# A causal mask written into PSUM by ScalarE instead of multiplied in by TensorE

### What is the reference?

```python
h = _layernorm(x) * (1 + ca) + sa
c_q, c_kv = h @ W_dq, h @ W_dkv
Q, K, V = heads(c_q @ W_uq), heads(c_kv @ W_uk), heads(c_kv @ W_uv)
scores = jnp.einsum('bqhd,bkhd->bhqk', Q, K) / math.sqrt(D_K)
scores = jnp.where(causal, scores, -jnp.inf)
out = jnp.einsum('bhqk,bkhd->bqhd', softmax(scores), V)
x = x + ga * (out @ W_o)
h = _layernorm(x) * (1 + cb) + sb
x = x + gb * ((h @ W1.T + b1) @ W2.T + b2)      # W1, W2, b1, b2 of the batch
```

### Which lines change?

Before each masked step but the first of a group, ScalarE writes the mask into the first 128 of the step's columns in PSUM, for two heads at a time, after both exps of the step before. TensorE waits for this, and its score product accumulates on it; the columns that are not masked become a second product that overwrites. The first step of each group keeps its mask product. `columns` counts mask columns in the first step alone, so the maxima are dealt out a little differently.

```diff
+    def mask_ahead(n):
+        qh, kb = steps[n]
+        return n > 0 and kb // QB == qh
+
+    def masks_upto(step, pair):
+        rounds, n = divmod(step, NST)
+        return 2 * (rounds * sum(map(mask_ahead, range(NST))) + sum(map(mask_ahead, range(n)))) + pair + 1
...
-        attention = GH * (width + diagonal * P) + 4 * width
+        attention = GH * (width + (slot % NST == 0) * P) + 4 * width
...
                         nc.scalar.activation(prob[:, n % 2, 2 * pair:2 * pair + 2, q0:NQ],
                                              st[:, pair, :, q0:NQ], ACT.Exp, scale=SCALE).then_inc(s["exped"], 1)
+                    if mask_ahead((n + 1) % NST):
+                        next_q0 = steps[n + 1][1] * P - steps[n + 1][0] * NQ
+                        for pair in range(2):
+                            act.wait_ge(s["exped"], step * 2 + pair + 1 + 2)
+                            nc.scalar.activation(st[:, pair, :, next_q0:next_q0 + P],
+                                                 mask_kq[:].rearrange("p (o q) -> p o q", o=1).broadcast_to([P, 2, P]),
+                                                 ACT.Identity).then_inc(s["mask_put"], 1)
...
-                pe.wait_ge(s["exped"], (b * NSL + slot) * 2 + pair + 1)
+                if mask_ahead(n):
+                    pe.wait_ge(s["mask_put"], masks_upto(b * NSL + slot, pair))
+                else:
+                    pe.wait_ge(s["exped"], (b * NSL + slot) * 2 + pair + 1)
                 for j in range(2):
                     h = g * GH + pair * 2 + j
+                    keys, queries = ks[:, h, kb * P:(kb + 1) * P], qs[:, h, qh * NQ + q0:(qh + 1) * NQ]
+                    if mask_ahead(n):
+                        last = mm(st[:, pair, j, q0:q0 + P], keys, queries[:, 0:P], start=False, stop=True,
+                                  skip_group_check=True)
+                        if q0 + P < NQ:
+                            last = mm(st[:, pair, j, q0 + P:NQ], keys, queries[:, P:NQ - q0], start=True, stop=True,
+                                      skip_group_check=True)
+                        continue
                     diagonal = kb // QB == qh
                     if diagonal:
                         mm(st[:, pair, j, q0:q0 + P], ident_b[:], mask_kq[:],
                            start=True, stop=False, skip_group_check=True)
-                    last = mm(st[:, pair, j, q0:NQ], ks[:, h, kb * P:(kb + 1) * P],
-                              qs[:, h, qh * NQ + q0:(qh + 1) * NQ], start=not diagonal, stop=True,
+                    last = mm(st[:, pair, j, q0:NQ], keys, queries, start=not diagonal, stop=True,
                               skip_group_check=True)
```

More of the change, by code:

```diff
@@ L311, in build @@
                  "scratch_ready scalar_took vector_took max_scores max_taken m_final m_split_step m_loaded "
-                 "scores exped probs_used u_taken sums_loaded inv_ready inv_stored inv_loaded "
+                 "scores mask_put exped probs_used u_taken sums_loaded inv_ready inv_stored inv_loaded "
                  "attn_normed wo_gated x1_biased bias_summed bias_ready out_stored").split()
```

### What did one profiled run look like?

The page is one execution under the profiler, slowest core; times in us unless marked ns, Lnnn a source line. Parts: engine busy times, 40 slices in busy tenths (PEclk is TensorE's granted clock), DMA queues, the critical chain, the costliest instruction groups (busy, mean ns, idle before and its releaser), DMA issues.

```text
span 1393.3 us, 25005 instructions
## 1 busy us (share of the span) xinstructions
PE 1306.3 (94%) x8744; PEld 639.0 (46%) x8744; DVE 1016.9 (73%) x3176; ACT 821.0 (59%) x1226; POOL 322.5 (23%) x307
## 2 busy tenths in 40 slices
PE   5679989999999999999999999999999999999996
PEld 4124335443554445544454435544355444544455
DVE  3777767876877778777787767787778777878724
ACT  4127756667547576566666665475755667645660
POOL 1300520126001360016301251013600145010202
PEclk9679989999999999999999999999999999999999
DMA  4770386508662195614665077631866238550141
GB/s 107 171 122 32 86 154 132 120 2 152 148 150 71 51 165 126 141 40 99 141 150 103 29 135 165 130 93 41 158 142 123 59 77 146 122 117 32 18 125 43
DMA packets 100220, 146.80 MB, mean 105 GB/s; under 512 B 18051, under 2 KB 55619, under 8 KB 100095
## 3 DMA queue, kind: packets, MB, share of 16 engines
q1 hardware_dynamic: 100095, 145.20, 49.1%
HBM read 101.26 MB, written 34.62 MB: 98 GB/s over the span
## 4 chain that ended last, share of the span: by engine, by line
PE 70%; DVE 15%; ACT 5%; issue 4%; DMA 2%; SPq 2%; POOL 1%; ACTq 0%; DVEq 0%; POOLq 0%
PE u L1332 16%; PE sm L1299 15%; PE st L1316 13%; DVE sm L949 5%; PE sm L1230 4%; PE sm L1272 4%; PE sm L1251 4%; PE sm L1277 4%; PE st L1314 3%; DVE mx L953 3%; PE sm L1227 2%; PE sm L1223 2%; PE sm L1234 2%; ACT prob L847 1%; ACT xn L824 1%
## 5 line engine op out<-in xcount | busy, mean ns | idle before, releaser
L847 ACT ACTIVATE prob<-st 128x1024 f32<-128x1024 f32 (+3 forms) x768 | 584.8, 811 | 324.1 <-PE st L1316 321.0
L949 DVE CUSTOM_DVE_ANT_0 sm<-sm,mask_qk 128x128 f32<-128x128 f32 (+3 forms) x1024 | 480.7, 513 | 166.8 <-PE sm L1299 162.9
L1299 PE MATMUL sm<-ks,qs 96*128 96x512 bf16 (+3 forms) x1536 | 451.6, 337 | 27.4 <-DVE mx L949 10.4
L1316 PE MATMUL st<-qs,ks 99*128 99x512 bf16 (+3 forms) x1536 | 408.5, 329 | 1.8 <-ACT prob L847 1.1
L953 DVE TENSOR_REDUCE mx<-sm 128x1 f32<-128x512 f32 x512 | 333.2, 685 | 56.9 <-PE sm L1299 54.5
L1332 PE MATMUL u<-prob,vs 128*32 128x512 f32 (+3 forms) x3072 | 328.7, 501 | 8.7 <-ACT us L835 8.3
L1299 PEld LDWEIGHTS sm<-ks,qs 96*128 96x128 bf16 x1536 | 139.7, 98 | 296.1 <-issue 80.0
L1314 PE MATMUL st<-mask_kq,ident_b 128*128 128x128 bf16 x1024 | 205.7, 221 | 17.1 <-DMA qs<-mrow 12.1
L1316 PEld LDWEIGHTS st<-qs,ks 99*128 99x128 bf16 x1536 | 148.5, 99 | 120.9 <-ACT prob L847 20.2
L688 POOL TENSOR_TENSOR rstd<-var,half 128x8 f32<-128x8 f32 x15 | 24.6, 1642 | 591.7 <-DVE var L934 591.7
L949 DVE DVE_READ_ACCUMULATOR2_ANT mx<- 128x1 f32 x1024 | 142.6, 139 | 0.0
(11 more groups left out here) (139 smaller groups left out, 998.7 us busy)
## 6 DMA issues: line engine op xcount, KB each, us to landing
qs<-parts_scratch SPq DMA_DIRECT2D x186, 128.0 KB, 4.7
ks<-parts_scratch SPq DMA_DIRECT2D x186, 128.0 KB, 7.3
parts_scratch<-parts SPq DMA_DIRECT2D x30, 768.0 KB, 5.9
w<-L_ffn_W_dram SPq DMA_DIRECT2D x16, 1024.0 KB, 5.4
uc<-us SPq DMA_DIRECT2D x124, 64.0 KB, 2.4
xa<-L_attn_x_dram SPq DMA_DIRECT2D x7, 1024.0 KB, 5.7
w<-L_attn_x_dram SPq DMA_DIRECT2D x7, 1024.0 KB, 6.2
w<-inv_scratch SPq DMA_DIRECT2D x14, 512.0 KB
```

What stands on the lines that cost most here:

```text
L847: nc.scalar.activation(prob[:, n % 2, 2 * pair:2 * pair + 2, q0:NQ], st[:, pair, :, q0:NQ], ACT.Exp, scale=SCALE).then_inc(s["exped"], 1)
L949: last = nc.vector.tensor_tensor_reduce(out=scores, in0=scores, in1=mask_qk[:, NQ - w:NQ], scale=1.0, scalar=LOWEST, op0=ALU.add, op1=ALU. ...
L1299: last = mm(bank[:, j * w:(j + 1) * w], qs[0:ROWS, h, qb * P:(qb + 1) * P], ks[0:ROWS, h, k0:k0 + w], start=True, stop=True)
L1316: last = mm(st[:, pair, j, q0:NQ], ks[:, h, kb * P:(kb + 1) * P], qs[:, h, qh * NQ + q0:(qh + 1) * NQ], start=not diagonal, stop=True, ski ...
```

### What were the times without the change?

| | before |
|---|---|
| median of 3 runs | 1393.76 us (1392.14 to 1395.7) |
| profiled execution, its own time | 1394.97 us |
| its span in the trace | 1393.3 us |
| mean granted TensorE clock | 0.971 |
| TensorE busy | 1306.3 us, 94% |
| VectorE busy | 1016.9 us, 73% |
| ScalarE busy | 821.0 us, 59% |
| GpSimd busy | 322.5 us, 23% |

### What was predicted before the run?

TensorE was taken to set the pace, busy 94% of the span with 70% of the chain. 37 - 15 - 13 = 9 us gained, from 1393.8 to about 1386 us, range 1368 to 1408 us.

### Did it help?

The edit hardly moved the run time (+0.21%).

| | before | after |
|---|---|---|
| median of 20 runs each | 1393.84 us | 1396.7 us |
| ratio, 95% interval | | 1.0021 (1.0011 to 1.003) |
| profiled execution, its own time | 1394.97 us | 1399.28 us |
| its span in the trace | 1393.3 us | 1396.6 us |
| mean granted TensorE clock | 0.971 | 0.968 |

The kernel became slower by 0.2%, about 3 us, where about 9 us of gain were forecast. The page of the changed kernel: busy times, then the chain that ended last.

What follows compares the result with a forecast made beforehand.

Steps and rivals of the forecast that it cites:

- 37 us of gross gain: Mask products leaving TensorE in 224 of 256 masked steps: seven eighths of the mask line's about 42 us, 37 us gained.
- 15 us where ScalarE has no idle time: Early in each batch's attention, three pairs of mask writes push everything by up to 1.9 us a batch, about 15 us.
- 13 us of longer hand-offs: Scores wait for both exps and a mask write, not one exp: 0.2 us lost at some eight steps a batch.
- The pace of the mask product: At a masked step's start each mask product takes 0.055 us of TensorE, about 0.22 us for four heads.
- The step that failed: Mask line has 3% of the chain, about 42 us; seven eighths of that, 37 us, was taken as gross gain.
- The eight: Steps a batch with exps 512 elements wide, where a 0.93 us ScalarE gap must hold 0.64 us of mask writes.
- My other way: Longer loop stalls TensorE 0.2 us in nearly all 224 steps, plus 15 us: about 1415 us; slower by over 0.3%: 0.28.

### Why was the prediction wrong?

The prediction was 37 us of gross gain, minus 15 us where ScalarE has no idle time, minus 13 us of longer hand-offs: 9 us faster. The kernel became about 3 us slower (ratio 1.0021, 1.0011 to 1.003). A batch has 48 steps, counted from 0; 28 of them, 224 in the eight batches, got the change.

**The main cause.** Taking the mask products off TensorE is worth only about 19 us, and ScalarE's writes cost about 22 us. With no mask at all in the 224 changed steps, the kernel took 0.9866 (0.9818 to 0.9914) of the time before, which is all that the change could gain. With ScalarE writing the mask into a tile that nobody reads it took 0.9956 (0.9938 to 0.9973), so about 12.5 us (5 to 20) go to ScalarE's time. The remaining 0.65 points up to 1.0021, 9 us (6 to 12), come from making the scores wait for the mask. So -18.7 + 12.5 + 9 = +3 us; the three are distances along one row of kernels and must add up to the outcome.

**The pace of the mask product was right, its worth was not.** That the product holds the array for 0.055 us (and a 512-column score 0.22 us, from 712.21 to the next product at 712.43 us in the kernel before), and that splitting a score into its first 128 columns and the rest costs nothing, came as read: where TensorE paced a step (steps 32 and 44 of a batch), the step became 0.23 us shorter without the four products. Had it been so in all 224 steps, the gain would have been 49 us.

**The step that failed: 3% of the chain, 42 us, seven eighths of it, 37 us.** I took the mask line's share of the chain that ended last for what its removal would give back. The measured gain was 18.7 us, 12 to 25 us in the interval. The share is at best an upper bound, because when a link is taken out the next longest path takes over. In the steps 8 to 10 of each batch the product had been on TensorE while ScalarE was late anyway: without any mask they take 2.79, 2.37 and 2.93 us against 2.79, 2.37 and 2.89 us before. Three steps at 0.22 us in eight batches are 5 us of the missing 18. That VectorE, which takes row maxima out of the same three PSUM banks that TensorE's next products need, hid the rest was tested: with maxima over half of the columns the kernel became 30 us faster, but taking the mask products away was still worth only 21 us (17 to 25); in two steps of a batch, 6 and 46, VectorE hid about 4 us in all. Where the rest of the 13 us went isn't settled. The traces only show that TensorE's weight loads wait longer for others when the product is gone, and part of that is not the product's doing. The waits of weight loads (us in total, times, longest) before:

```profile
PEld sm L1299 <- DVE mx L949: 69.8, 122, 1.6
...
PEld st L1314 <- ACT prob L847: 19.9, 31, 0.8
PEld sm L1299 <- ACT parts L806: 19.8, 35, 0.9
```

without any mask in the changed steps:

```profile
PEld sm L1309 <- DVE mx L959: 81.5, 157, 1.6
...
PEld st L1325 <- ACT prob L857: 32.3, 48, 1.7
PEld sm L1309 <- ACT parts L816: 27.9, 42, 1.0
```

and in the kernel before with only the new dealing of the maxima, which the kernel without masks shares:

```profile
PEld sm L1299 <- DVE mx L949: 75.1, 130, 1.6
...
PEld st L1314 <- ACT prob L847: 27.6, 40, 1.5
PEld sm L1299 <- ACT parts L806: 23.8, 35, 1.0
```

The loads of the maxima wait 12 us longer for VectorE and 8 us longer for ScalarE to empty a bank of a side task, those of the masked steps' scores 12 us longer for the exps. But 5, 4 and 8 us of that come with the dealing alone. Part of such a wait lies under running products, so these don't add up to a time.

**Where ScalarE has no idle time: right.** Forecast was up to 1.9 us a batch, 15 us in all. With the mask product kept in the four masked steps 8 to 11 of each batch the kernel took 0.9926 (0.99 to 0.9952), 13.2 us (9 to 17) below the changed one. There ScalarE runs exps, mask, normalising and exps end to end, each pair of writes adds 0.61 us, and TensorE waited up to 1.87 us for a mask. With the mask written where nobody reads it, steps 8 to 10 alone took 1.5 us a batch more than without writes, 12 us.

**The longer hand-off: about the right size, only in part where it was forecast.** Forecast were 0.2 us in eight steps a batch, 13 us. Between the kernel that writes the mask beside and the changed one lie 9 us (6 to 12). The eight are the steps behind which a mask write must fit ahead of exps 512 elements wide. In four of them, 21, 25, 33 and 45, the step grew by 0.25, 0.27, 0.36 and 0.13 us, in the other four by nothing, and steps 26 and 46 gave 0.28 and 0.12 us back: 0.61 us a batch, 5 us. The other 4 us were in no term. In five of the first seven batches of the profiled execution TensorE's granted clock fell to half in steps 8 to 12, for 23.8 us in all; 20.4 us of that came right behind a wait of 1.7 to 1.9 us for a mask. Step 10 took 3.7 to 5.0 us in these batches, and 3.21 us in the two others, exactly what it takes where the mask is written beside: 4 us over the seven. In the kernel before, the clock fell nowhere in these steps of the first seven batches; with the mask written beside it did so once. My other way, 60 us of cost against 37 us of gain, had the size of both wrong.

**The new dealing of the maxima** wasn't in the sum, and rightly so: on its own it gave 0.9991 (0.9976 to 1.0007).

### What carries over to other kernels?

The share of an instruction in the chain of waits bounds what its removal can give; here 42 us on the chain, 37 us of them taken away, were worth 19 us. Before work moves to an engine with idle time on average, look for the stretch in which that engine has none: leaving 32 of the 224 steps as they were gave back 13 us and turned a loss of 0.2% into a gain of 0.7%. And price the wait apart from the work: the writes cost 12.5 us as work and 9 us more because the next products waited for them. Look at the granted clock behind the longest of these waits, batch by batch, as a median over batches can hide it or look like a longer hand-off.

### What did the runs show of the hardware?

ScalarE's mask write into PSUM, 128x256 elements from bf16 to f32, took 394 ns; the same copy into SBUF (as bf16) took 421 ns. The group of instructions in the kernel that writes it beside:

```profile
L866 ACT ACTIVATE spare<-mask_kq 128x256 bf16<-128x256 bf16 x448 | 162.8, 421 | 0.0
```

The Trainium skill, "ScalarE: Activation LUTs", section "Step-by-step: what each stage is for", says that PSUM is the quicker target for a ScalarE result. The trace agrees, by 27 ns, though the output types differ here, so the port alone isn't shown to be the reason.

The granted clock of TensorE fell to half in short stretches within some of the batches. In the kernel before, by stretches of the timeline (length, busy us of each engine, granted clock, DMA share, GB/s):

```profile
823.90:827.40 3.50, 1.88 (x13) 0.40 (x11) 1.71 (x3) 3.50 (x7) 3.34 (x4) 1.00 1.08 136
827.40:830.80 3.40, 3.40 (x13) 1.09 (x6) 0.62 (x2) 1.38 (x3) 2.28 (x3) 0.50 1.07 163
830.80:834.20 3.40, 3.40 (x22) 1.37 (x21) 2.64 (x8) 3.40 (x6) 2.31 (x3) 0.99 1.06 139
```

TensorE had been busy for 1.88 of 3.5 us, waiting on ScalarE; then it was granted 0.50, the level of 1.2 GHz, for 3.4 us, and it recovered. The changed kernel shows the same in its own trace: behind a wait of 1.16 us the eight products into `u` took 1.94 us at half clock.

```profile
832.78 1.94 PE L1360 MATMUL u<-prob,vs 128*32 128x512 f32 x8 [1.16 <-ACT us L845]
```

The Trainium skill, "TensorE: Matmul & The Clock Gate", section "Part 1: The HAM clock gate (the "warmup" mystery)", says that the gate grants half or full rate by how busy TensorE has been of late. The trace agrees: both falls shown here stand behind a stretch in which TensorE was waiting for about half of the time. So a wait on ScalarE can cost TensorE time after it has ended. Of the 22 us that the writes cost, about 4 us look to be of this kind, by step 10 of the batches with and without such a fall in one execution. A wait doesn't always bring it: in the fifth batch the first product waited 1.87 us for its mask too, and the clock stayed at 1.00 in the stretches before and behind the end of that wait:

```profile
758.90:762.30 3.40, 1.70 (x14) 0.38 (x11) 2.97 (x12) 3.08 (x5) 0.21 (x2) 1.00 0.52 124
762.30:765.70 3.40, 2.52 (x26) 1.31 (x27) 1.95 (x11) 3.40 (x9) 0.64 (x1) 1.00 0.22 52
```
